# Softmax sums turned beside the maxima and spread by DMA through DRAM; the context's scaling and low part on GpSimd

**Profile.** One profiled execution on the slowest core, in us unless ns is written; L12 is line 12 of the kernel. 1 busy time (PEld: TensorE's weight loads), 2 busy tenths in 40 slices (PEclk: granted clock), 3 DMA queues, 4 the chain that ended last, 5 costly groups with the idle time before them and its releaser, 6 DMA issues.

```text
span 1732.7 us, 27454 instructions
## 1 busy us (share of the span) xinstructions
PE 1657.8 (96%) x9416; PEld 1331.5 (77%) x9416; DVE 1174.8 (68%) x2758; ACT 977.3 (56%) x2258; POOL 437.3 (25%) x670
## 2 busy tenths in 40 slices
PE   6799988899999999999999899999999999999999
PEld 4688766667676777767777568888999999999998
DVE  6799775777777767685867737767565656565643
ACT  5788753777676767676767654634242424242422
POOL 5788530323132313223231212010101010101010
PEclk8899998999999999999999989999999999999999
DMA  7122233443444434344433524576646464646451
GB/s 308 51 97 79 92 122 97 99 99 93 116 100 117 99 97 125 81 123 99 99 88 85 183 104 170 209 279 241 243 170 243 170 243 170 244 170 243 171 195 67
DMA packets 61826, 254.81 MB, mean 147 GB/s; under 512 B 10580, under 2 KB 15956, under 8 KB 45944
## 3 DMA queue, kind: packets, MB, share of 16 engines
q1 hardware_dynamic: 61688, 253.06, 44.8%
HBM read 153.93 MB, written 48.23 MB: 117 GB/s over the span
## 4 chain that ended last, share of the span: by engine, by line
PE 77%; DVE 9%; ACT 4%; DMA 4%; SPq 2%; issue 2%; POOL 1%; DVEq 0%; POOLq 0%; ACTq 0%
PE psum L82 21%; PE psum L83 20%; PE psum L84 20%; PE psum L1632 4%; PE psum L1660 3%; PE psum L1613 3%; SPq L920 2%; DVE psum L1165 2%; PE psum L1538 2%; ACT psum L1408 1%; DMA k_stack<-k_samples 1%; DMA k_raw<-in_w_in 1%; DVE k_tokens L1216 1%; DVE k_samples L1206 1%; PE psum L1556 1%
## 5 line engine op out<-in xcount | busy, mean ns | idle before, releaser
L1408 ACT ACTIVATE psum<-psum,b_mx 128x512 f32<-128x512 f32 (+3 forms) x512 | 259.1, 507 | 199.4 <-DVE b_mx L1165 197.2
L1165 DVE CUSTOM_DVE_ANT_0 psum<-psum,b_mask 128x512 f32<-128x512 f32 (+3 forms) x512 | 244.4, 504 | 141.8 <-PE psum L1613 141.0
L2489 ACT ACTIVATE k_act<-k_stack_f,k_smalls 128x512 f32<-128x512 f32 x112 | 81.0, 723 | 336.5 <-DVE k_stack_f L2277 336.5
L1418 ACT ACTIVATE k_exps<-psum 128x512 f32<-128x512 f32 (+1 forms) x384 | 204.1, 533 | 20.6 <-PE psum L1632 18.7
L1632 PE MATMUL psum<-k_stack 98*128 98x512 f32 (+3 forms) x512 | 159.3, 353 | 16.5 <-ACT k_exps L1418 16.2
L2130 POOL TENSOR_SCALAR k_result<-k_result,k_pb 128x512 f32<-128x512 f32 x32 | 59.9, 1886 | 448.4 <-DVE k_result L2196 448.4
L2256 DVE TENSOR_TENSOR k_act_lo<-k_act,k_act_hi 128x512 fp32r<-128x512 f32 x112 | 77.3, 691 | 130.9 <-ACT k_act_hi L2492 130.8
L1613 PE MATMUL psum<-k_stack 96*128 96x512 f32 (+3 forms) x512 | 150.1, 335 | 2.5 <-ACT psum L1408 2.5
L82 PE MATMUL psum<-k_act_hi,k_w_hi 128*128 128x512 f32 x384 | 150.9, 393 | 0.6 <-DVE k_act_lo L2256 0.6
L83 PE MATMUL psum<-k_act_lo,k_w_hi 128*128 128x512 f32 x384 | 150.7, 392 | 0.0
L84 PE MATMUL psum<-k_act_hi,k_w_lo 128*128 128x512 f32 x384 | 150.4, 392 | 0.0
(11 more groups left out here) (368 smaller groups left out, 4563.7 us busy)
## 6 DMA issues: line engine op xcount, KB each, us to landing
k_stack<-w_factors SPq DMA_DIRECT2D x35, 1792.0 KB, 8.0
k_stack<-k_samples SPq DMA_DIRECT2D x384, 128.0 KB, 2.4
k_weights<-w_factors SPq DMA_DIRECT2D x17, 1792.0 KB, 7.6
x<-k_tokens SPq DMA_DIRECT2D x10, 1024.0 KB, 4.1
k_tokens<-x SPq DMA_DIRECT2D x8, 1024.0 KB, 5.0
d<-k_result SPq DMA_DIRECT2D x32, 256.0 KB, 2.5
k_raw<-x SPq DMA_DIRECT2D x8, 1024.0 KB, 4.8
k_raw<-d SPq DMA_DIRECT2D x8, 1024.0 KB, 7.0
```

Of the source, the lines that this page charges most:

```text
L1165: last = dve.tensor_tensor_reduce(got, got, mask[:, S - width:S], -INV_SQRT_DH, -2.0 * MASKED, ALU.add, ALU.min, mx[n % 2][:, h, t:t + 1])
L1408: act.activation(sc(n, u)[:, at:at + width], sc(n, u)[:, at:at + width], ACT.Exp, bias=mx[n % 2][:, h, t:t + 1], scale=-1.0, accum_out=sum ...
L1418: act.activation(exps[n % 2][:, h, at:at + width], by_key(n, u)[:, 0:width], ACT.Exp, scale=INV_SQRT_DH).then_inc(k_act, 1)
L2489: act.activation(act_f[:], whole_tile, ACT.Gelu, bias=small(smalls, "b1", 2 * pair % M + second)).then_inc(pair_gelu, 1)
```

**Old kernel.**

| | value |
|---|---|
| time, median of 3 runs | 1733.81 us (1732.76 to 1736.29) |
| span of the profiled execution | 1732.7 us |
| TensorE busy (matmuls) | 1657.8 us, 96% |
| VectorE busy | 1174.8 us, 68% |
| ScalarE busy | 977.3 us, 56% |
| GpSimd busy | 437.3 us, 25% |
| DMA | 254.81 MB, mean 147 GB/s |

**Reference program.**

```python
x = _L0_cond_ref(x, condB_theta, condB_phi)
x = _L1_cond_ref(x, condB_t, ...)
x = _L2_cond_ref(x, condB_safetyscore, ...)
...
    h = layernorm(x, gamma1, beta1)
    Q = (h @ Wq + bq).reshape(B, T, N_HEADS, D_HEAD).transpose(0, 2, 1, 3)
    K = ...; V = ...
    scores = jnp.einsum('bhqd,bhkd->bhqk', Q, K) / np.sqrt(D_HEAD)
    scores = jnp.where(causal, scores, -jnp.inf)
    attn = jax.nn.softmax(scores, axis=-1)
    ctx = jnp.einsum('bhqk,bhkd->bhqd', attn, V)
    ctx = ctx.transpose(0, 2, 1, 3).reshape(B, T, C)
    attn_out = ctx @ Wo + bo
    x1 = x + attn_out
    h2 = layernorm(x1, gamma2, beta2)
    ff = jax.nn.gelu(h2 @ W1 + b1, approximate=False) @ W2 + b2
    x2 = x1 + ff
    return x + g * (x2 - x)
```

**Patch.** The row sums of group `n-1` are accumulated into columns of the same tile (`cols`) that holds the maxima of group `n`, and one TensorE transpose of 48 columns turns both (`maxima(n, 0)`); the last group's sums have a transpose of their own (`last_sums`). VectorE inverts them after the transpose, from PSUM, as 16 rows of 128 (`invert`). SyncE stores these rows in a DRAM buffer of 8 KB (`recs_out`) and reads them back with each head's row repeated over 32 partitions, into a 128x512 tile in SBUF (`recs_in`). GpSimd multiplies the context by this tile (`over_sums`) and makes the low part (`ctx_low`), both moved from VectorE. The spread copy on GpSimd and the four transposes a group on TensorE are gone, and with them a use of the two rotating PSUM banks in each slot. One call in TensorE's `beside` and one memset of each `cols` tile go with this; the feed-forward part counts its loads on a semaphore of the attention part instead of its own. These last are left out below.

```diff
@@ -727,6 +727,7 @@
 AFTER = B
 
 
+SUMS_AT, REC_ROWS = 32, 64
 U_TILES = ((T - 1,), (T - 2, 0), (1,))
 K_TILES = ((0,), (1, T - 1), (2,))
 UNITS = HG * len(U_TILES)
@@ -764,17 +765,16 @@
     b, g = divmod(n, G)
     each = lambda name, s, tiles, who: [(name, s, t, who) for t in tiles] if present(s) else []
     qk = [("q", *divmod(n + 1, G), "dve"), ("k", *divmod(n + 1, G), "dve")] if 0 <= n + 1 < GROUPS else []
-    bc = [("bc", *divmod(n - 2, G), "dve")] if 0 <= n - 2 < GROUPS else []
     v = each("v", values_in(n)[0], values_in(n)[1], "dve")
     after_in = [("tin", AFTER, t, "act") for t in range(T)] if n == GROUPS - 1 else []
     after_back = [("tb", AFTER, j, "act") for j in range(J)] if n == GROUPS else []
     if g == 0:
-        return qk + each("st", b + 1, range(J), "dve") + bc + v + after_back
+        return qk + each("st", b + 1, range(J), "dve") + v + after_back
     if g == 1:
-        return qk + each("tin", b + 1, range(T), "act") + bc + v
+        return qk + each("tin", b + 1, range(T), "act") + v
     if g == 2:
-        return qk + each("tb", b + 1, range(J), "act") + bc + each("wo", b - 1, range(J - 1), "dve")
-    return qk + each("wo", b - 1, (J - 1,), "dve") + after_in + v[:2 * (n < 0)] + bc + each("p", b + 2, (0,), "dve") + v[2 * (n < 0):]
+        return qk + each("tb", b + 1, range(J), "act") + each("wo", b - 1, range(J - 1), "dve")
+    return qk + each("wo", b - 1, (J - 1,), "dve") + after_in + v[:2 * (n < 0)] + each("p", b + 2, (0,), "dve") + v[2 * (n < 0):]
 
 
 PJ, PJ_TAKEN, _taken = {}, [], {"act": 0, "dve": 0}
@@ -809,7 +809,7 @@
     qk, tok, x = keep["samples"][:, 0, :, :], keep["samples"][:, 1, :, :], keep["tokens"]
     first, first_d = keep["raw"][:, 4, :, :], keep["raw"][:, 5, :, :]
     d_out, v_other = keep["result"][:, 0::2, :], keep["result"][:, 1::2, :]
-    rec_rows = keep["early"][:].rearrange("p (t h d) -> p t h d", t=T, h=HG)
+    over = keep["early"]
     xh, xl = keep["normed"][:, 0:J, :], keep["normed"][:, J:2 * J, :]
     stack = keep["stack"]
     v = late("v", [P, T, D], F32, V)
@@ -822,13 +822,15 @@
     ctx_at = lambda n: unscaled[:, n % (G + 1), :]
     psb = sb("p", [3 * R + 2, S], F32R)
     mask = sb("mask", [P, S])
-    mx = [sb(f"mx{k}", [P, HG, T]) for k in range(2)]
+    cols = [sb(f"cols{k}", [P, SUMS_AT + HG * T + 2 * T]) for k in range(2)]
+    mx_at = lambda n, h, t=0, width=1: cols[n % 2][:, (h // 2 * (SUMS_AT + HG * T) + h % 2 * T + t):(h // 2 * (SUMS_AT + HG * T) + h % 2 * T + t) + width]
+    sum_at = lambda n, h, t: cols[(n + 1) % 2][:, SUMS_AT + T * h + t:SUMS_AT + T * h + t + 1]
+    rec_rows = keep["maxima"][REC_ROWS:REC_ROWS + HG * T, :].bitcast(F32)
     max_hi, max_lo = (keep["maxima"][DH * k:DH * k + 2 * T, :] for k in range(2))
-    sums, recs = [sb(f"sums{k}", [P, HG, T]) for k in range(2)], sb("recs", [P, HG, T])
     st, mv = sb("st", [P, T, 6]), sb("mv", [P, T, 2])
     var, rstd = sb("var", [P, T]), sb("rstd", [P, T])
     gate_h = sb("gate_h", [P, B])
-    strength, mod, half_b2 = sb("strength", [P, B]), sb("mod", [P, B]), sb("half_b2", [P, 1])
+    strength, mod, half_b2 = (cols[0][:, at:at + w] for at, w in ((2 * T, B), (2 * T + B, B), (2 * T + 2 * B, 1)))
     halves = (slice(0, B // 2), slice(B // 2, B))
     by_tile = lambda a: a.rearrange("p (t k) -> p t k", t=T)
     tokens_of = lambda b: x if b == AFTER else tok
@@ -860,7 +862,8 @@
     s_full, s_dve, e_act = sem("s_full"), sem("s_dve"), sem("e_act")
     max_full, max_set, max_ld = sem("max_full"), sem("max_set"), sem("max_ld")
     k_full, k_act, cut = sem("k_full"), sem("k_act"), sem("cut")
-    v_done, ctx_out, rec_set, rec_spread = sem("v_done"), sem("ctx_out"), sem("rec_set"), sem("rec_spread")
+    v_done, ctx_out, rec_set, rec_moved = sem("v_done"), sem("ctx_out"), sem("rec_set"), sem("rec_moved")
+    over_set = sem("over_set")
     ch_set, cl_set, qk_hi, p_hi = sem("ch_set"), sem("cl_set"), sem("qk_hi"), sem("p_hi")
     mid_set, stat_set, mv_set, var_set, rstd_set = sem("mid_set"), sem("stat_set"), sem("mv_set"), sem("var_set"), sem("rstd_set")
     normed, xh_set, xl_set = sem("normed"), sem("xh_set"), sem("xl_set")
@@ -870,6 +873,7 @@
     by_key = lambda n, u: psum[:, 5 + u % 2, :]
     ctx_bank = psum[:, 1, :]
     max_out = ctx_bank[0:2 * T, 0:P]
+    sums_out = lambda n: ctx_bank[SUMS_AT:SUMS_AT + HG * T, 0:P] if n < GROUPS - 1 else ctx_bank[SUMS_AT:SUMS_AT + HG * T, P:2 * P]
 
     def wait_full(eng, name):
 
@@ -927,6 +931,18 @@
                 for k, rows in enumerate((max_hi, max_lo)):
                     sp.dma_start(stack[n % 2][3 * DH + k:3 * DH + k + 1, 2 * (2 * half + h), :].bitcast(F32),
                                  rows[T * h:T * (h + 1), :].bitcast(F32)).then_inc(max_ld, 16)
+
+        def recs_out(n):
+            sp.wait_ge(rec_set, n + 1)
+            if n:
+                sp.wait_ge(rec_moved, 32 * n)
+            sp.dma_start(io["recs"].rearrange("h (t q) -> (h t) q", t=T), rec_rows).then_inc(rec_moved, 16)
+
+        def recs_in(n):
+            sp.wait_ge(rec_moved, 32 * n + 16)
+            if n:
+                sp.wait_ge(over_set, n)
+            sp.dma_start(over[:], io["recs"].unsqueeze(1).to_broadcast([HG, DH, S])).then_inc(rec_moved, 16)
 
         def steered_out(b):
             wait_taken(sp, ("st", b, J - 1))
@@ -973,11 +989,15 @@
                     attention_out(b - 1, 3)
                 if 0 <= n < GROUPS:
                     max_rows(n, 0)
+                if 0 <= n - 1 < GROUPS:
+                    recs_out(n - 1)
                 if g == 2 and present(b - 1):
                     attention_out(b - 1, 0)
                     attention_out(b - 1, 1)
                 if 0 <= n + 1 < GROUPS:
                     stack_rows(n + 1, (2, 3))
+                if 0 <= n - 1 < GROUPS:
+                    recs_in(n - 1)
                 if n == GROUPS - 1:
                     after("w2")
                 if n == GROUPS + 1:
@@ -991,13 +1011,6 @@
             pool.tensor_scalar(var[:], mv[:, :, 1], LN_EPS, None, ALU.add).then_inc(var_set, 1)
             pool.wait_ge(var_set, b + 1)
             pool.tensor_tensor(rstd[:], var[:], keep["minus_half"][:], ALU.pow).then_inc(rstd_set, 1)
-
-        def spread_recs(n):
-
-            pool.wait_ge(rec_set, n + 1)
-            if n:
-                wait_full(pool, ("bc", *divmod(n - 1, G)))
-            pool.tensor_copy(rec_rows, recs[:].rearrange("p h t -> p t h").unsqueeze(3).to_broadcast([P, T, HG, DH])).then_inc(rec_spread, 1)
 
         def split(b, j):
             wait_taken(pool, ("tb", b, j))
@@ -1009,10 +1022,19 @@
             pool.tensor_tensor(by_tile(xl[:, j, :]), scaled(b, j), by_tile(xh[:, j, :].bitcast(F32)), ALU.subtract).then_inc(xl_set, 1)
 
         def ctx_high(n):
-            wait_taken(pool, ("bc", *divmod(n, G)))
+            pool.wait_ge(over_set, n + 1)
             if n >= G:
                 wait_full(pool, ("wo", n // G - 1, J - 1))
             pool.tensor_copy(ch[:, n % G, :], ctx_at(n)).then_inc(ch_set, 1)
+
+        def over_sums(n):
+            pool.wait_ge(rec_moved, 32 * (n + 1))
+            pool.wait_ge(ctx_out, n + 1)
+            pool.tensor_tensor(ctx_at(n), ctx_at(n), over[:], ALU.mult).then_inc(over_set, 1)
+
+        def ctx_low(n):
+            pool.wait_ge(ch_set, n + 1)
+            pool.tensor_tensor(low_at(n), ctx_at(n), ch[:, n % G, :].bitcast(F32), ALU.subtract).then_inc(cl_set, 1)
 
         def stacked_ones():
 
@@ -1051,16 +1073,19 @@
                     for j in range(J):
                         split(b + 1, j)
                 if 0 <= n - 1 < GROUPS:
-                    spread_recs(n - 1)
                     cut_later(n - 1, 0)
                 if g == 1 and present(b + 1):
                     prepare_rstd(b + 1)
                 if n == GROUPS - 1:
                     prepare_rstd(AFTER)
+                if 0 <= n - 2 < GROUPS:
+                    over_sums(n - 2)
                 if g != 2 and 0 <= n - 2 < GROUPS:
                     if g == 3:
                         ctx_high(n - 3)
+                        ctx_low(n - 3)
                     ctx_high(n - 2)
+                    ctx_low(n - 2)
 
         return ahead, slots
 
...
@@ -1163,7 +1190,7 @@
                 width = P * (t + 1)
                 got = sc(n, u)[:, at:at + width]
                 last = dve.tensor_tensor_reduce(got, got, mask[:, S - width:S], -INV_SQRT_DH, -2.0 * MASKED, ALU.add, ALU.min,
-                                                mx[n % 2][:, h, t:t + 1])
+                                                mx_at(n, h, t))
                 at += width
             last.then_inc(s_dve, 1)
 
@@ -1233,20 +1260,10 @@
             qk_low(*divmod(n, G), m)
 
         def invert(n):
-            dve.wait_ge(e_act, exps_until(n, UNITS - 1))
+            dve.wait_ge(max_full, 2 * n + 3)
             if n:
-                dve.wait_ge(rec_spread, n)
-            dve.reciprocal(recs[:], sums[n % 2][:]).then_inc(rec_set, 1)
-
```

(64 more changed lines are left out.)

**Estimate beforehand.** The prediction took TensorE's time to bound the attention stage: 1733.8 us, less 19.7 for the removed transposes, plus 3 for the last groups, made 1717 us, range 1709 to 1728, with 0.89 on faster.

**After the run.** Run time stayed within half a per cent, down by 0.27%.

The changed kernel takes 1729.48 us (median of 20 runs, 1723.25 to 1738.50) against 1733.87 us (20 runs of the kernel before): a ratio of 0.9973, 95% interval 0.9963 to 0.9984. That is 4.4 us faster. The forecast was 1717 us, 17 us faster, with 1709 to 1728 as its range.

The account below looks back on a forecast made before the run.

Parts of the forecast that it names:

- TensorE is busy 79 of 80 us, so every microsecond taken from it counts: Attention stage, 400 to 480 us: TensorE, busy 78.94 of 80 us at clock 1.00, sets the pace, so its time counts.
- The transposes' 19.7 us: Attention groups: removing four transposes of the spread reciprocals saves TensorE 0.62 us a group, 19.7 us over 32 groups.
- VectorE's relief gives almost nothing: Attention stage: VectorE loses a 0.69 us multiplication a group and a subtraction, gaining almost nothing, as TensorE idles 1 us in 80.
- GpSimd has room: Attention groups: GpSimd takes both full-tile operations at 1.28 us each, 1.95 us more a group, 62 us in all, under half busy.
- The two transfers have time: Reciprocals' two DMAs in each slot: they have about 22 us, against a landing of 2.4 us for a larger one.
- Three us taken back for the last groups: Last groups, where waits rule: GpSimd's longer chain before the last output products takes back 3 of the 19.7 us.
- The rival, SyncE's queue bringing the next rows late: SyncE's queue, blocked until GpSimd's product, delays rows 1 us a group, 32 us against 19.7: 1746 us; slower given 0.05.

**Why the prediction was wrong.**

The main cause: in three slots of four, the TensorE time of the removed transposes was not on the path, and in the fourth it came free only together with a PSUM bank. (A slot handles one group of four heads, in 12 steps counted from 0; four slots make a sample of about 90 us, and the output products lie in the third.) With three of the four transposes left out of the kernel before, 14.7 us less work for TensorE, it ran only 2.7 us faster (0.21%, interval 0.06 to 0.37%), and one sample at full clock took 90.20 us for 90.27. The change gained 4.4 us, and at full clock the gain lies in the slot of the output products, through the bank. So the forecast had the direction right, but in part by luck, as its sum had no term for this.

- **TensorE is busy 79 of 80 us, so every microsecond taken from it counts: wrong, and the step that failed.** The share is a union of spans in which a matmul shows 0.39 us while its successor starts 0.23 us later, so short waits vanish inside it. With 0.46 us of work a slot less, about 1.6 us in 80, the share fell only from 78.94 to 78.18 us in the window from 400 to 480, and the slots stayed as long. The Trainium skill has the rule, in "Perfetto Trace Analysis", section Identifying the Most-Contended Engine: matmul busy time is a poor measure of how near the limit TensorE is, since matmuls are pipelined, and the share of peak arithmetic and the busy share of the weight loads are the better ones. This trace agrees for the weight loads: PEld was busy 57.9 us of the same 80, about as much as VectorE with 56.6 and ScalarE with 55.9, and so gave no reason to call TensorE's time the only limit.
- **The transposes' 19.7 us: mis-sized by the place where they stood.** Step 7 did become shorter, by 0.36 to 0.76 us, but in three slots of four the next transpose, that of the maxima, had to wait for ScalarE's copy of the context (0.49 and 0.28 us) or for VectorE's maxima (0.41 us). In the second slot of a sample 2.72 us from the step's first score to that transpose became 2.82, with 0.49 us of it idle.
- **What made the third slot faster was not in the sum: the PSUM bank.** The transposed reciprocals held one of two rotating banks from step 7 until VectorE had multiplied with them. In the slot of the output products TensorE waited for this multiplication at step 9, 0.36 us each time. At step 7 it would have waited for the other bank had the transposes not filled the time: with three of them left out it stood idle there for 0.37 us. Without transposes and bank use this slot takes 23.80 us for 25.03, which is 9.8 us for eight samples. With only the bank use put back, and hardly any work, step 7 was again 2.92 us, the slot 24.58 us, and the kernel took 1735.36 us. So the 0.62 us of the transposes could be gained in this slot once the bank was free, and not before. The diff showed it (the list of bank uses lost an entry in each slot), and so did the chain of waits before, with VectorE's multiplication on it for 0.70 us just ahead of an output product.
- **The new reciprocal was left out of the sum.** Over 16 partitions with 128 elements each it takes 952 ns, where 128 partitions with 16 each took 252 ns, and it stands at step 8 ahead of the row maxima that the exponentials wait for. Replaced by a copy of 285 ns, the kernel took 1727.12 us, which its interval does not tell from the changed kernel, but one sample at full clock took 0.5 us less, 4 us for eight: about half of the 7.2 us that the other three slots gave back.
- **VectorE's relief gives almost nothing: wrong for the changed kernel.** With scaling and low part put back on VectorE the changed kernel took 1745.56 us, 16.1 us more, for 1.37 us of work a slot. That is slower than before (ratio 1.0073): turning and spreading the sums in the new way, with a multiplication that reads SBUF, cost time by itself, and the move to GpSimd more than paid for it. What the relief would give without the new reciprocal beside it was not tested.
- **GpSimd has room: right.** It took on both operations at 1.28 us each, as the sum had them. TensorE waited for GpSimd once, for 2.7 us, on an operation of the exponentials, and just as long in the kernel before.
- **The two transfers have time: right, though one was misread.** The tile of repeated rows is 256 KB and not smaller than the 128 KB rows it was compared with. GpSimd's waits ahead of its multiplication ended with ScalarE's copy of the context each time, and never with this transfer.
- **Three us taken back for the last groups: not needed.** From the last row maximum to the end the kernel took 739.2 us before and 738.8 after, in one profiled execution each; in the experiments' profiles it is 739.0 to 742.3.
- **The rival, SyncE's queue bringing the next rows late: did not occur.** VectorE's idle time that ended with the landing of rows was 17.3 us before and 16.9 after, and SyncE waited for GpSimd's product once from 400 to 1000 us, for 5.6 us.

What stays open: moving the turn of the maxima one step on removed the wait for ScalarE's copy but left the time where it was (1732.08 us, an interval that overlaps with the changed kernel's), as TensorE then waited up to 0.86 us for the exponentials. Which change of ScalarE's order would free these steps was not tried.

**What to carry to other kernels.**

A share of 99% for a pipelined engine doesn't say that its time is the path: look at the start of each step, and ask what the next instruction waits for once the removed one is gone. Count what a removed instruction held as well as what it took. Here 14.7 us of TensorE work, left out while the PSUM bank was still used, gave 2.7 us; with the bank free too, the slots of the output products became 9.8 us shorter in all, and 6.2 us of this went again when only the bank use was put back. Where an operation moves, price it anew in its new shape, above all if it lands ahead of what another engine waits for.

**What the runs showed of the hardware.**

VectorE's reciprocal costs far more along the free axis than a copy: 252 ns for 128x16 from SBUF and 952 ns for 16x128 from PSUM, so about (952 - 252) / 112 = 6.2 ns more for each further element of a partition (some of it may be PSUM's), while a copy of the same 16x128 from PSUM took 285 ns. The Trainium skill says in "VectorE: DVE Perf Modes", section First, the fixed hardware budget, that a reciprocal is an iterative division with a repeat count of 8. This agrees in kind with the durations here.

With scaling back on VectorE, reading two tiles of SBUF, the multiplication took 0.69 us in most slots but 1.81 us in the third slot of six samples, where GpSimd had begun a subtraction 0.03 us before. In the timeline of the two engines:

```profile
615.21 1.81 DVE L1258 TENSOR_TENSOR k_unscaled<-k_unscaled,k_early 128x512 f32<-128x512 f32 x1
```

```profile
615.18 1.30 POOL L1022 TENSOR_TENSOR k_normed<-k_samples,k_normed 128x512 fp32r<-128x512 f32 x1
```

VectorE's operation ends at 617.02, 0.54 us after GpSimd's end at 616.48, and is 1.12 us longer than elsewhere. The Trainium skill, in "SBUF — State Buffer", section SBUF: two separate sides, says that the two engines share a port pair which an operation of VectorE with two SBUF inputs and one of GpSimd take in turn, each for its whole length; this trace fits that roughly, as 0.54 us behind GpSimd's end is a little less than the whole 0.69. The kernel before read one operand from PSUM there and took 0.69 us each time (686 to 690 ns), also where operations of GpSimd ran beside it.
